# Feed-forward plan: GpSimd's cost of six row transfers counted as 3.85 turns instead of 4.3

## What was changed

The plan advances GpSimd's clock by 3.85 turns for each unit of six scatters or six gathers, in place of 4.3. No instruction's operands or size change; what may differ is the order of the items, of the jobs and of GpSimd's list, as all come out of the same plan.

```diff
@@ ffn_schedule, GpSimd's part of the plan
             if units and units[0][0] <= pool_t:
                 _, what, q, b = units.pop(0)
                 pool.append((what, q, b))
-                pool_t += 4.3
+                pool_t += 3.85
                 if (q, b) == (groups[group[q]][-1], B - 1):
                     landed[group[q]] = pool_t + 2
                 continue
@@
             if ok:
                 gathers.pop(0)
                 pool.append((what, q, b))
-                pool_t += 4.3
+                pool_t += 3.85
                 waiting.append((pool_t + 1.7, q, b))
                 continue
             pool_t += 0.1
```

## The computation

```python
    x = x + attn_a(_layernorm(x), ...)
    x = x + ffn(_layernorm(x), gate_w, w1, w2, shared_w1, shared_w2)
    x = x + attn_b(_layernorm(x), delta, alpha, beta, gamma)
    x = x + ffn(_layernorm(x), gate_w, w1, w2, shared_w1, shared_w2)

def ffn(x, gate_w, w1, w2, shared_w1, shared_w2):    # 16 experts, the best 6 of each token
    shared_out = silu_and_mul(xf @ shared_w1.T) @ shared_w2.T
    probs = softmax(xf @ gate_w.T)
    routing_weights, selected = top_k(probs, 6)
    combine = zeros((T, 16)).at[arange(T)[:, None], selected].add(routing_weights)
    gate_up = einsum('th,eoh->teo', xf, w1)
    moe_out = einsum('te,tei,ehi->th', combine, silu_and_mul(gate_up), w2)
    return moe_out + shared_out
```

## The kernel as it stood

| | before |
|---|---|
| median of 3 runs | 2140.82 us (2139.65 to 2144.95) |
| profiled execution, its own time | 2142.19 us |
| its span | 2140.4 us |
| PE busy | 1970.3 us (92%) |
| DVE busy | 1379.7 us (64%) |
| ACT busy | 1223.1 us (57%) |
| POOL busy | 1111.3 us (52%) |
| mean granted clock of TensorE | 0.948 |

### One profiled run, no edit

One profiled execution on the slowest core, in us unless ns is written; L12 is line 12 of the kernel. 1 busy time (PEld: TensorE's weight loads), 2 busy tenths in 40 slices (PEclk: granted clock), 3 DMA queues, 4 the chain that ended last, 5 costly groups with the idle time before them and its releaser, 6 DMA issues.

```text
span 2140.4 us, 43521 instructions
## 1 busy us (share of the span) xinstructions
PE 1970.3 (92%) x11870; PEld 1385.5 (65%) x11870; DVE 1379.7 (64%) x3810; ACT 1223.1 (57%) x3036; POOL 1111.3 (52%) x1284
## 2 busy tenths in 40 slices
PE   5887999899884999999999999999999599999997
PEld 4434444444433777777777777777777477777775
DVE  4667789687884776444476576655776264666657
ACT  2565576577763565555566565555666355555553
POOL 1434455355672467775320456666566467526535
PEclk9788899799976999999999999999999799999998
DMA  3186796656605655766555565645656466767724
GB/s 115 33 217 139 209 236 140 192 121 109 119 20 137 189 168 175 237 220 192 164 157 160 176 201 179 217 149 166 202 169 215 143 191 219 226 190 237 212 83 131
DMA packets 262463, 361.43 MB, mean 169 GB/s; under 512 B 51552, under 2 KB 226976, under 8 KB 261536
## 3 DMA queue, kind: packets, MB, share of 16 engines
q1 hardware_dynamic: 224608, 256.35, 42.7%
q0 software_dynamic: 36864, 100.71, 14.7%
q10 hardware_dynamic: 768, 1.57, 0.4%
HBM read 209.34 MB, written 180.22 MB: 182 GB/s over the span
## 4 chain that ended last, share of the span: by engine, by line
PE 58%; POOL 3%; DVE 2%; issue 2%; DMA 2%; ACT 1%; SPq 0%; POOLq 0%; DVEq 0%; ACTq 0%
PE ffn_psum L1764 31%; PE ffn_psum L1793 15%; PE ffn_psum L1773 5%; PE ffn_psum L1732 5%; POOL rows L1341 2%; POOL xs L1326 1%; DMA rows<-ys,idx 1%; PE ffn_psum L1745 1%; DMA xin<-xs 0%; PE ffn_psum L1809 0%; DMA xs<-xn,idx 0%; ACT xn L1413 0%; PE ffn_psum L1807 0%; ACT L1394 0%; ACT L1393 0%
## 5 line engine op out<-in xcount | busy, mean ns | idle before, releaser
L1764 PE MATMUL ffn_psum<-w,xt 128*128 (+1 forms) x2152 | 737.0, 465 | 6.8 <-issue 6.3
L1341 POOL DMA_INDIRECT rows<-ys,idx x384 | 374.6, 976 | 323.1 <-DMA ys<-yo 121.8
L1764 PEld LDWEIGHTS ffn_psum<-w,xt 128*128 128x128 f32 x2152 | 367.9, 191 | 135.2 <-issue 20.8
L1366 ACT ACTIVATE sg<-ffn_psum 128x176 f32<-128x176 f32 x602 | 191.0, 317 | 457.0 <-PE ffn_psum L1764 456.9
L1793 PE MATMUL ffn_psum<-wd,ah 128*128 (+1 forms) x1806 | 445.1, 315 | 1.9 <-DVE al L1536 1.7
L1536 DVE TENSOR_TENSOR al<-ffn_psum,ah 128x256 fp32r<-128x256 f32 x602 | 254.4, 423 | 214.7 <-ACT ah L1373 208.1
L470 DVE TENSOR_TENSOR a<-a 128x1024 f32<-128x1024 f32 (+2 forms) x304 | 328.2, 1105 | 91.8 <-ACT a L366 91.4
L366 ACT ACTIVATE a<-attn_psum 128x1024 f32<-128x1024 f32 (+1 forms) x320 | 290.4, 942 | 128.7 <-PE attn_psum L690 128.1
L1326 POOL DMA_INDIRECT xs<-xn,idx x288 | 286.5, 995 | 132.2 <-issue 77.0
L1530 DVE TENSOR_TENSOR ac<-sg,ffn_psum 128x64 f32<-128x64 f32 x602 | 131.4, 218 | 294.1 <-ACT sg L1366 269.2
L1793 PE MATMUL ffn_psum<-wd,al 128*128 (+1 forms) x1204 | 312.8, 281 | 0.0
(11 more groups left out here) (192 smaller groups left out, 2419.6 us busy)
## 6 DMA issues: line engine op xcount, KB each, us to landing
xin<-xs SPq DMA_DIRECT2D x474, 128.0 KB
ys<-yo SPq DMA_DIRECT2D x474, 128.0 KB
acc<-x SPq DMA_DIRECT2D x24, 512.0 KB, 4.3
qt<-by_head SPq DMA_DIRECT2D x42, 256.0 KB, 8.9
kt<-by_head SPq DMA_DIRECT2D x42, 256.0 KB, 8.5
xs<-x SPq DMA_DIRECT2D x3, 2944.0 KB, 20.6
by_head<-sq SPq DMA_DIRECT2D x14, 512.0 KB, 6.0
by_head<-cs SPq DMA_DIRECT2D x14, 512.0 KB, 8.0
```

What stands on the lines that cost most here:

```text
L1341: pool.indirect_dma_start(rowset(q, b)[:, k, :], None, ys[g % 3][0:NBK[g] * P, :], bass.IndirectOffsetOnAxis(at, 0)).then_inc(s_rows[j % 4 ...
L1764: last = pe.matmul(GU(n)[:, 0:wide], x[:, k * P:(k + 1) * P], of(k), start=k == 0, stop=k == KE - 1)
```

## Forecast, written ahead of the run

The prediction took TensorE as saturated in feed-forward except for one 22.5 us pause, ended by GpSimd's last scatter. It summed 2141 - 12 (shorter pause, less low clock) + 2 (new waits) = 2131 us, range 2113 to 2151.

## Timing with the edit

Run time went down by 0.74%.

| | before | after |
|---|---|---|
| median | 2141.91 us (4 runs, 2139.65 to 2144.95) | 2127.70 us (4 runs, 2124.73 to 2128.20) |
| ratio | | 0.9926, 95% interval 0.9907 to 0.9945 |
| span of the profiled execution | 2140.4 us | 2123.0 us |
| TensorE's longest pause in feed-forward | 22.5 us | 5.0 us |
| GpSimd's waits for statistics, from 690 us on | 162.3 us | 91.0 us |

The account below looks back on a forecast made before the run.

Parts of the forecast that it names:

- Only the pause of 22.5 us matters, and GpSimd's last scatter ends it.: Feed-forward: TensorE is saturated except one 22.5 us pause on a new group's rows, ended after GpSimd's last scatter at 1697 us.
- 3.85 is nearer to the measured 3.4 turns for six transfers, so more transfers stand ahead of each root, part of GpSimd's 42.0 us of waits is filled, and the last scatter comes sooner.: GpSimd's list, 205 us ahead of the pause's end: more transfers before each root fill part of 42.0 us behind VectorE's statistics.
- All items that TensorE can do before that group are done in either plan, so its arrival at the pause hardly moves.: TensorE ahead of the pause: its arrival hardly moves, so the pause shrinks by what GpSimd gains.
- The pause shrinks by half, 11 us, and 1 us of low clock is saved.: TensorE's feed-forward pause: half of it, 11 us, plus 1 us of low clock is gained, together -12 us.
- 2 us are lost to new waits elsewhere.: Elsewhere in feed-forward: R items offered earlier use up filler, and small shifts can leave a pause; 2 us taken back.
- The tail isn't touched.: Kernel's end: last gathers start at 2066 us behind the last stored block, 75 us before the end, and are real work.
- The strongest way to slower: VectorE's statistics or row sums come later against real GpSimd; pause grows by half or another 10 us opens: 2152 us; slower 0.20.

## Looking back

### Why the time came out as predicted, and which steps did not hold

The main cause: the plan with the smaller cost puts VectorE's statistics of the last second-pass step at turn 440 instead of 447, and these statistics release the last GpSimd job that holds up TensorE's longest pause. GpSimd's root behind them and the four units of scatters behind the root end that much sooner: the last scatter comes 11.3 us sooner, counted from the first item of group 3. The router items that need the same step's norm move forward with it and fill idle time of TensorE. So the pause falls from 22.5 to 5.0 us. GpSimd's own new list is not needed for this: with its old list kept, but for two gathers, and only the other engines' lists of the new plan, the kernel took 2129.07 us against 2141.05, 12.0 us of gain where the change has 14.2 us. These runs change TensorE's, VectorE's and ScalarE's lists together. That it is VectorE's turn is read from the traces, where the root waits for the statistics, and no run moves it by itself.

- *Only the pause of 22.5 us matters, and GpSimd's last scatter ends it.* Right. The stretch from group 3 to group 5, with the pause in it, gave 13.7 us of the change's 14.2 us.
- *3.85 is nearer to the measured 3.4 turns for six transfers, so more transfers stand ahead of each root, part of GpSimd's 42.0 us of waits is filled, and the last scatter comes sooner.* This is the main step that failed. Six roots of the new list have one unit more ahead of them, but the last root ahead of the pause does not: the same four units stand behind it. With the new list alone the pause stayed at 22.6 us; with the old order of all roots and the other engines' new lists it was 3.6 us. Filled waits further ahead came back as waits for VectorE: with the new list alone GpSimd stood 15.5 us, in place of 6.6 us, for the slots of the group's first scatter, which started at the same time as before. Filling a wait can help where the units go ahead of that last root: in the kernel before, with the last root moved behind two of the four units and the one two ahead of it behind one unit more, the pause was 16.2 us and the time 2134.94 us against 2142.03. But the last scatter came only 4.6 us of a possible 14 sooner, as the root ahead of it now waited 5.1 us for its own statistics. Nor is a cost nearer to the measured one better by itself: with the gathers alone at 3.85 the kernel took 2150.56 us against 2142.03, as six units stood behind the last root.
- *All items that TensorE can do before that group are done in either plan, so its arrival at the pause hardly moves.* This failed as well, by 8 us. Counted from group 3's first item TensorE stops at 205.2 us before and at 213.0 us after. Four router items and the counting of chosen rows behind them, some 5 us of matmuls, moved from behind the pause to ahead of it; the rest are short waits and items that stand further apart. The moved work is a gain, as it is done while TensorE would have stood idle: the stretch behind the pause, from group 4's first item to group 5's, is 6.2 us shorter (204.6 and 198.4 us).
- *The pause shrinks by half, 11 us, and 1 us of low clock is saved.* The pause shrank by 17.5 us: it ended 9.8 us sooner, counted from group 3's first item, and began 7.8 us later. The last scatter came 11.3 us sooner, but the block was in 1.6 us later behind it. That the 11 us fit the scatter is luck, as they were taken as half of the pause for a reason that did not hold. Nothing of the low clock was saved: in the 10 us behind the pause the granted clock is 0.73 before and 0.71 after.
- *2 us are lost to new waits elsewhere.* About right in size: of the 7.8 us by which TensorE stops later, 2.7 us are not moved work.
- *The tail isn't touched.* Right: GpSimd waits 40.2 us before and 39.6 us after for the last stored blocks, and the stretch to the end differs by 2.0 us.
- *The strongest way to slower: statistics or row sums against the real GpSimd.* It did not come with the change, but it is real. GpSimd's new list with the other engines' old lists took 2206.18 us, as VectorE waited 67.3 us for a gather; GpSimd's old list with the other engines' new ones took 2148.15 us, with 11.3 us of such a wait. The two parts of a plan belong together.

### What to carry to other kernels

When lists of several in-order engines come from one static plan, a changed cost acts through every list: before crediting a reordering, find which engine's turn releases the last step ahead of the pause, and count what stands behind that release. Look also at which work moved into the pause. Split a plan change by taking one engine's list from one plan and the rest from the other. Here two such runs showed which part sets the pause, and a third, with two gathers moved, that GpSimd's list must only keep up. Compare stages from a common item on, as here some 6 of 17 us between two spans lay in a part that was the same.

### What the runs showed of the hardware

A pause of 5.0 us lowered TensorE's clock as much as one of 22.5 us. Windows of 10 us behind the pause, before and after; the columns are those of the 40 us windows, with the granted clock third from the end:

```profile
1702.00:1712.00 10.00, 10.00 (x46) 7.95 (x47) 2.35 (x8) 6.24 (x18) 0.00 (x0) 0.73 0.33 106
```

```profile
1686.00:1696.00 10.00, 9.61 (x41) 6.80 (x41) 1.99 (x7) 5.12 (x10) 7.56 (x9) 0.71 0.56 201
```

The four matmuls of one item right behind the pause and those of the next item, after:

```profile
1688.99 2.71 PE L1764 MATMUL ffn_psum<-w,xt 128*128 x4
1692.71 1.35 PE L1764 MATMUL ffn_psum<-w,xt 128*128 x4
```

2.71 us and then 1.35 us, a factor of two: 1.2 and then 2.4 GHz, so 0.71 and 0.73 are mixtures of these two levels. The pauses of 4.3 and 3.6 us, in the kernels with GpSimd's old list and the other engines' new ones, left 0.71 and 0.69 in the 10 us behind them, and one of 10.8 us, with the scatters alone at 3.85, left 0.58. So a shorter pause did not mean less low clock in these runs. The Trainium skill, "TensorE: Matmul & The Clock Gate", part 1 on the HAM clock gate, says that the activity monitor's trace events set 4 or 8 of 8 pulses and no number between; these rows agree.
